# A vision tower with attention and routed experts: the steps of both loops written out, and TensorE's order of work in a step changed

### What does this kernel compute?

```
h = silu(x) @ W_base.T + sigmoid(x[..., None] * bases).flat @ W_spline.T + biases   # embedding
n = layernorm(h); q, k, v = split(n @ w_qkv)
for each chunk of 128 tokens:                           # state S per image and head
    o = (q k^T * decay_mask) v + (q * q_dec) S
    S = blk * S + (k * k_dec)^T v
h = h + o @ w_proj + b_proj
n = layernorm(h); gate = n @ Wg + bg
w = softmax of the two largest gates
out = h + sum over those two experts of w_e * (gelu(n @ W1[e] + b1[e]) @ W2[e] + b2[e])
```

### What does the change do?

Both loops are gone: every step of the 64 groups and of the 92 blocks is written out, and every wait is on a constant. The order inside a step of the group stage changes. On TensorE the embedding of the next group and the projections come directly after the first transpose, and the transpose of h2 and the gate come later; the gate is written into the bank of the projections and outer products (columns 256 to 291 of qkv_ps) instead of the scores' bank, and so waits until k and v have been read from there. On VectorE the choice of experts (gate_experts) is made one step later, ahead of decay_qk, and the spread of h2 (gate_spread) goes behind the masks. On ScalarE the squares and the copy of the embedding go first. The embedding gets a second buffer.

```diff
-        embed_T = sb("embed_T", [P, 2 * CHUNK])
+        embed_T = [sb(f"embed_T{s}", [P, 2 * CHUNK]) for s in range(2)]
...
-        GATE, H = slice(0, TILES * (EXPERTS + 1)), slice(0, TILES * C)
+        GATE, H = slice(2 * CHUNK, 2 * CHUNK + TILES * (EXPERTS + 1)), slice(0, TILES * C)
...
-        def groups(eng, step):
-            lead = 3 * PER
-            loops = (GROUPS - lead) // PER - 1
-            for c in range(lead):
-                step(group(c))
-            with eng.Fori(0, loops) as i:
-                for c in range(lead, lead + PER):
-                    step(group(c, i))
-            for c in range(lead + PER * loops, GROUPS + STAGES - 1):
+        def groups(step):
+            for c in range(GROUPS + STAGES - 1):
                 step(group(c))
...
-        def blocks(eng, step):
...
+        def blocks(step):
+            for c in range(BLOCKS + 2):
                 step(blk(c))
...
             def copy_embed(v):
                 act.wait_ge(embed_ready, v.count(1))
-                if v.back(1).exists:
-
-                    act.wait_ge(kv_ready, v.back(1).count(1))
+                if v.back(2).exists:
+
+                    act.wait_ge(kv_ready, v.back(2).count(1))
...
                 if w.exists:
+                    square_h2(w)
+                if v.exists:
+                    copy_embed(v)
+                if w.exists:
                     copy_h2(w)
-                    square_h2(w)
                 if u.exists:
                     copy_qkv(u)
                 if z.exists:
                     gap_tanh(z)
                 if f.exists:
                     features(f, 0)
-                if v.exists:
-                    copy_embed(v)
...
-            def gate_spread(w):
+            def gate_spread(w, u):
                 mean = gate_sb[:, :, EXPERTS]
+
                 dve.wait_ge(gate_ready, w.count(1))
+                if u.exists:
+                    dve.wait_ge(mid_ready, u.count(1))
...
                 if u.exists:
                     deviations(u)
-                if w.exists:
-                    gate_spread(w)
+                if z.exists:
+                    gate_experts(z)
                 if u.exists:
                     decay_qk(u)
-                if z.exists:
-                    find_member(z)
                 if a.exists:
                     for r in range(4):
                         mask_scores(a, r)
+                if z.exists:
+                    find_member(z)
                 if w.exists:
-                    gate_experts(w)
+                    gate_spread(w, u)
...
-            def gate(w):
+            def gate(w, u):
                 pe.wait_ge(h2_copied, w.count(1))
+                if u.exists:
+                    pe.wait_ge(v_done, u.count(2))
+                    pe.wait_ge(q_dec_done, u.count(2))
...
             def step(t):
                 f, v, u, a, w, z, y = stages(t)
                 if u.exists:
                     turn_h(u)
-                if w.exists:
-                    turn_h2(w, u)
+                if v.exists:
+                    embedding(v)
+                if u.exists:
+                    project_in(u)
                 if y.exists:
                     count_group(y)
-                if u.exists:
-                    project_in(u)
                 if w.exists:
-                    gate(w)
-                if v.exists:
-                    embedding(v, w)
+                    turn_h2(w, v)
                 if a.exists:
-                    scores(a, w, u)
+                    scores(a, u)
+                if w.exists:
+                    gate(w, u)
                 if u.exists:
                     outer(u)
```

More of the change, by code:

```diff
@@ L59, with __init__ @@
 class Turn:
-    def __init__(self, i, c, per, total):
-        self.i, self.c, self.per, self.total = i, c, per, total
+    def __init__(self, c, per, total):
+        self.c, self.per, self.total = c, per, total
     def back(self, n):
-        return Turn(self.i, self.c - n, self.per, self.total)
+        return Turn(self.c - n, self.per, self.total)
     def ahead(self, n):
-        return Turn(self.i, self.c + n, self.per, self.total)
+        return Turn(self.c + n, self.per, self.total)
     @property
     def exists(self):
-        assert self.i is None or self.c >= 0, "peel more steps before the loop"
-        return 0 <= self.c and (self.i is not None or self.c < self.total)
+        return 0 <= self.c < self.total
     @property
@@ L81, in number @@
     def number(self):
-        return self.c if self.i is None else self.i * self.per + self.c
+        return self.c
     @property
     def chunk(self):
-        return self.c // 2 if self.i is None else self.i * (self.per // 2) + self.c // 2
+        return self.c // 2
     def count(self, each, events=None):
[L90 to L93, removed]
+        return each * self.c + (each if events is None else events)
     def nth(self, slots, each):
-        if self.i is None:
-            return each * (self.c // slots + 1)
-        return self.i * (self.per // slots * each) + each * (self.c // slots + 1)
+        return each * (self.c // slots + 1)
 def build_tower(nc, x, front_w, front_scale, front_bias, wqk, wkv, wproj, bproj, slope_cols, slope_rows, slope_keys,
@@ L332, in build_tower, with group @@
         block = ctx.enter_context(nc.Block())
[L334 to L338, removed]
+        def group(c):
+            return Turn(c, PER, GROUPS)
         STAGES = 7
-        def groups(eng, step):
-            lead = 3 * PER
-            loops = (GROUPS - lead) // PER - 1
-            for c in range(lead):
-                step(group(c))
-            with eng.Fori(0, loops) as i:
-                for c in range(lead, lead + PER):
-                    step(group(c, i))
-            for c in range(lead + PER * loops, GROUPS + STAGES - 1):
+        def groups(step):
+            for c in range(GROUPS + STAGES - 1):
                 step(group(c))
@@ L356, in stages, with blk @@
             return [t.back(n) for n in range(STAGES)]
-        def blk(c, i=None):
-            return Turn(i, c, SLOTS, BLOCKS)
-        def blocks(eng, step):
[L362 to L369, removed]
+        def blk(c):
+            return Turn(c, SLOTS, BLOCKS)
+        def blocks(step):
+            for c in range(BLOCKS + 2):
                 step(blk(c))
@@ L396, in load_x @@
                 if f.back(2).exists:
-                    read, = values(sp, f.back(2).count(3))
-                    sp.wait_ge(feat_done, read)
+                    sp.wait_ge(feat_done, f.back(2).count(3))
                 src = x[TILES * two(f):TILES * (two(f) + 1), :, bass.ds(f.chunk * CHUNK, CHUNK)]
@@ L404, in spread_heads @@
             def spread_heads(u):
-                copied, scored = values(sp, u.count(2), u.back(2).count(4))
                 if u.back(2).exists:
-                    sp.wait_ge(scores_ready, scored)
-                sp.wait_ge(qk_copied, copied)
+                    sp.wait_ge(scores_ready, u.back(2).count(4))
+                sp.wait_ge(qk_copied, u.count(2))
                 for r in range(4):
@@ L425, in _ @@
                 sp.dma_start(dst[:], src).then_inc(loaded, 16)
-            groups(sp, step)
+            groups(step)
             sp.dma_start(scratch[NO_BUCKET:NO_BUCKET + GT, :].rearrange("(p b) k -> p (b k)", b=TILES),
@@ L444, in load_block @@
                 if k.back(SLOTS).exists:
-                    past, = values(sp, k.back(SLOTS).nth(2, SENT))
-                    sp.wait_ge(stored[two(k)], past)
+                    sp.wait_ge(stored[two(k)], k.back(SLOTS).nth(2, SENT))
                 sp.dma_start(rows[k.slot][:, :, :].rearrange("p b k -> p (b k)"),
@@ L459, in _ @@
                 load_block(blk(c))
-            blocks(sp, block_step)
+            blocks(block_step)
             for s in range(2):
@@ L486, in find_pair @@
             def find_pair(z):
-                found, members, turned = values(pool, z.count(GATED), z.back(1).count(1), z.back(1).count(1))
-                pool.wait_ge(loaded, ALL_LOADED)
-                pool.wait_ge(gate_step, found)
+                pool.wait_ge(gate_step, z.count(GATED))
                 if z.back(1).exists:
-                    pool.wait_ge(member_done, members)
-                    pool.wait_ge(low_tanh_done, turned)
+                    pool.wait_ge(member_done, z.back(1).count(1))
+                    pool.wait_ge(low_tanh_done, z.back(1).count(1))
                 gp.tensor_scalar(low_key[:, :], low_at[:, :], float(EXPERTS - 1), None, ALU.mult).then_inc(pair_step, 1)
@@ L499, in weigh_pair @@
             def weigh_pair(z):
-                turned, = values(pool, z.count(1))
-                pool.wait_ge(loaded, ALL_LOADED)
-                pool.wait_ge(low_tanh_done, turned)
+                pool.wait_ge(low_tanh_done, z.count(1))
                 for n in range(2):
@@ L510, in number_tokens @@
                 if z.back(PER).exists:
```

(101 more changed lines are left out.)

### Where does the old version spend its time?

The page is one execution under the profiler, slowest core; times in us unless marked ns, Lnnn a source line. Parts: engine busy times, 40 slices in busy tenths (PEclk is TensorE's granted clock), DMA queues, the critical chain, the costliest instruction groups (busy, mean ns, idle before and its releaser), DMA issues. The chain is left out here.

```text
span 1565.1 us, 65067 instructions
## 1 busy us (share of the span) xinstructions
PE 1305.4 (83%) x24796; PEld 913.8 (58%) x24796; DVE 842.4 (54%) x3768; ACT 682.6 (44%) x1911; POOL 858.0 (55%) x1222
## 2 busy tenths in 40 slices
PE   4988988989879888888988988519988888888994
PEld 2776766767657676676766766404444444444542
DVE  2677656657556575564755777603444444444442
ACT  3444333333323343332433343106666666666662
POOL 1255445445344453543545455605777777777777
PEclk9999878778777796785978899659999999999998
DMA  2212212112111121111212221144443344434430
GB/s 65 52 51 54 52 42 51 47 38 55 38 44 46 39 55 38 48 44 37 53 39 52 47 55 35 42 148 131 130 121 114 115 123 120 117 113 122 126 104 1
DMA packets 99965, 109.72 MB, mean 70 GB/s; under 512 B 21952, under 2 KB 71783, under 8 KB 99728
## 3 DMA queue, kind: packets, MB, share of 16 engines
q1 hardware_dynamic: 79760, 88.45, 20.8%
q0 software_dynamic: 19968, 17.66, 4.4%
HBM read 67.48 MB, written 25.39 MB: 59 GB/s over the span
## 5 line engine op out<-in xcount | busy, mean ns | idle before, releaser
L572 POOL DMA_INDIRECT out<-result,rows x368 | 376.3, 1023 | 164.7 <-issue 164.4
L543 POOL DMA_INDIRECT scratch<-sent,dest x256 | 258.6, 1010 | 71.8 <-issue 67.6
L523 POOL TENSOR_TENSOR rstd<-var,minus_half 128x4 f32<-128x4 f32 x64 | 66.5, 1039 | 344.3 <-DVE var L779 344.3
L702 ACT ACTIVATE hidden<-score_ps,weights 128x512 f32<-128x512 f32 x368 | 222.9, 688 | 70.0 <-PE score_ps L1222 70.0
L1222 PE MATMUL score_ps<-x_T,weights 64*128 64x256 f32 x1472 | 185.6, 392 | 50.6 <-ACT x_T L695 50.6
L808 DVE TENSOR_TENSOR probs<-score_ps,decay_mask 128x512 f32<-128x512 f32 x256 | 158.9, 682 | 110.2 <-PE score_ps L1059 110.1
L635 ACT ACTIVATE heads_T<-score_ps 128x256 f32<-128x256 f32 x64 | 24.5, 383 | 386.8 <-PE score_ps L1157 386.8
L976 DVE TENSOR_TENSOR weighted<-front_ps,rows 128x512 f32<-128x512 f32 x92 | 63.6, 691 | 239.4 <-PE front_ps L1244 239.4
L1222 PEld LDWEIGHTS score_ps<-x_T,weights 64*128 64x128 f32 x1472 | 138.2, 188 | 82.7 <-issue 57.2
L1234 PE MATMUL qkv_ps<-hidden,weights 128*64 128x512 f32 x736 | 178.2, 605 | 0.0
L1059 PEld LDWEIGHTS score_ps<-qk_heads 8*64 8x64 f32 x8192 | 120.1, 146 | 43.9 <-issue 23.8
(11 more groups left out here) (150 smaller groups left out, 2327.1 us busy)
## 6 DMA issues: line engine op xcount, KB each, us to landing
weights<-in_bucket_weights SPq DMA_DIRECT2D x92, 388.0 KB, 3.2
xin<-in_x SPq DMA_DIRECT2D x128, 128.0 KB, 2.8
qk_heads<-qk_T SPq DMA_DIRECT2D x256, 64.0 KB
rows<-scratch SPq DMA_DIRECT2D x92, 140.0 KB, 2.1
out<-result,rows POOLq DMA_INDIRECT x368
scratch<-sent,dest POOLq DMA_INDIRECT x256
scratch<-padding_sb SPq DMA_DIRECT2D x29, 140.0 KB, 2.0
padding_sb<-in_padding SPq DMA_DIRECT2D x1, 140.0 KB, 2.3
```

The lines of the kernel that those rows point to most:

```text
L523: gp.tensor_tensor(rstd[two(u)][:, :], var[:, :], minus_half[:, :], ALU.pow).then_inc(rstd_done, 1)
L543: gp.indirect_dma_start(out=scratch[:, :], out_offset=bass.IndirectOffsetOnAxis(ap=dest[two(y)][:, b:b + 1], axis=0), in_=sent[y.slot][:, ...
L572: gp.indirect_dma_start(out=out.rearrange("b t c -> (b t) c"), out_offset=bass.IndirectOffsetOnAxis(ap=ids, axis=0), in_=result[two(k)][:, ...
L702: sc.activation(hidden[two(k)][n][:, :].rearrange("p (q i t) -> p i q t", q=2, i=2), up_ps[:, 2 * (n // 2):2 * (n // 2) + 2, 2 * P * (n % ...
```

### How long did it take before?

| what | value |
|---|---|
| median of 3 runs | 1571.2 us (1568.5 to 1583.22) |
| profiled execution, its own time | 1567.18 us |
| its span | 1565.1 us, 65067 instructions |
| busy: PE / PEld / DVE / ACT / POOL | 1305.4 / 913.8 / 842.4 / 682.6 / 858.0 us |
| 200 to 800 us: PE busy, granted clock | 519.9 us of 600, 0.76 to 0.78 |
| 1100 to 1300 us: PE busy, granted clock | 179.28 us of 200, 1.00 |

### What was predicted before the run?

TensorE was taken to bound the group stage, the first 1005 us. 110 us gained in looped steps, less 16 us elsewhere and a few clock drops, net about 90: 1480 us predicted, 1425 to 1535 in 8 of 10.

### Faster or slower?

The kernel now needs 0.67% more time.

The changed kernel takes 1581.88 us (median of 20 runs, 1573.89 to 1587.25) beside 1572.99 us for the kernel before: ratio 1.0067, 95% interval [1.0044, 1.009]. It is slower, by 0.7%.

What follows compares the result with a forecast made beforehand.

Steps and rivals of the forecast that it cites:

- the loops cost 3.1 us in a step: Group stage: looped steps take 16.2 us, written-out ones 13.1; over 48 looped steps that would be 149 us.
- the choice of experts, put ahead of decay_qk, delays v and so the gate: Group stage: 1.98 us of VectorE work before decay_qk; TensorE's gate starts some 1.5 to 2 us after scores end.
- a step with that wait takes 13.9 us at full clock: Group stage, new order: about 13.9 us a step at full clock, against 16.2 us in the loop.
- the last term, "a few clock drops remain": Group stage: a few falls of TensorE's granted clock stay after the change; no size given, net gain about 90 us.
- the sum of 110 us gained and 16 lost: Group stage: 48 looped steps gain 16.2 - 13.9 us each, 110 us; some 20 others lose 0.8 each, 16 us.
- The way to the other side that the prediction named: Group stage: the new wait halves the clock in most steps; 68 steps at about 17.3 us, 1590 us; slower by over 1%: 0.08.

### Why was the prediction wrong?

The main cause of the outcome: writing out the loops gained what the new order then lost. The old order with the loops written out, and nothing else changed, took 1470.12 us, 0.9352 of the time before; the new order on top of it took 1581.88 us, 1.0067. It lost some 110 us because each step in the middle of the group stage takes 15.6 instead of 14.0 us, and most of that is TensorE's clock: with the wait ahead of the gate filled by products on 128 rows that nothing reads, the changed kernel took 1502.22 us, and the granted clock of its middle 600 us rose from 0.77 to 0.91. The same filling on 8 rows left the clock at 0.79 and the kernel at 1592.15 us, so it is the clock and not the filled time that won those 80 us.

- The prediction said that the loops cost 3.1 us in a step, by an "issue" wait at each iteration's start and a fallen clock, and that 149 us lay there. That the loops cost time was right, the size too large: the run with the loops alone written out gained about 100 us, with steps of 14.0 us and not 13.1. Straight code also stands on "issue", 15 times in 600 us at scores and heads, up to 2.4 us. The Trainium skill (Runtime: NRT & Kernel Launch, Instruction fetch mechanics) says that a taken branch whose target is not in the pages at hand forces a fetch before execution goes on; the waits of 2.56 and 1.53 us at the start of an iteration in the trace before agree with it. It also calls the cost of fetching straight code mostly hidden. That the waits on "issue" in straight code are fetches no run shows; if they are, the 2.4 us here differ from what the Trainium skill says, and the measurement decides.
- The prediction said that the choice of experts, put ahead of decay_qk, delays v and so the gate, which starts 1.5 to 2 us after the scores. That is what the trace shows: 1.98 us of VectorE work forecast there, 1.90 found (511.88 to 513.78), and 54.1 us in 37 waits ahead of the gate between 200 and 800 us, some 1.5 us each.
- The prediction said that a step with that wait takes 13.9 us at full clock. It is 13.1: 6.91 us from the step's opening to the gate, and 6.18 from the gate to the next opening, as the run with the filled wait shows. At full clock the new order would have been hardly slower than the old one (12.95 us from 504.79 to 517.74 in the run with the loops alone written out). So this term was put too high, and it did not cause the miss.
- The step that failed was the last term, "a few clock drops remain", which the sum of 110 us gained and 16 lost turns into a net of 90, so some 4 us in all. The clock fell in every step, around the gate, and the leg from the gate to the next opening took 8.3 to 9.7 us in the 38 steps between 200 and 800 us, 8.6 on average, instead of 6.2. The term measured about 2.4 us a step; filling the wait on 128 rows won back 1.2 of them (15.6 us a step became 14.4), for there too the clock still fell 12 times in 600 us. In the sum's own terms: the 48 steps that had been looped gained 11.8 us and not 110 (759.3 us from the opening at 148.98 to that at 908.32 before, 747.5 us from 166.57 to 914.08 after), and the other steps lost 28 us and not 16.
- The way to the other side that the prediction named, a clock that halves in most steps, was the mechanism of the outcome, at 1582 us where it had put 1590. The outcome lies within 1% of the time before, which had a chance of 0.05, and slower by over 1% had 0.08; both were too small.
- The prediction gave no reason for so small a term. In the first 200 us, before the loop first jumps back, the old order kept a clock of 0.93 with two waits of about 0.75 us a step, beside which a wait of 1.5 us may have looked harmless. But the same stretch held a sign against it: the step from 150.10 to 165.00 us took 14.9 us, with its last 128x256 products at the lower clock (1.22 us) and no wait of TensorE longer than 0.84 us.

```profile
150.10 0.66 PE L1026 MATMUL front_ps<-ident,sent 128*64 128x128 f32 x8 [0.73 <-DVE sent L830]
...
161.92 1.22 PE L1101 MATMUL qkv_ps<-state_mid,decay_diag 128*128 128x256 f32 x2
...
165.00 0.66 PE L1026 MATMUL front_ps<-ident,sent 128*64 128x128 f32 x8 [0.84 <-DVE sent L830]
```

- So the length of the wait was the wrong thing to compare. Filling it with equally long products on 8 rows left the clock at 0.79, although TensorE then stood at most 0.8 us ahead of the gate. The new order sets that wait directly behind the scores, which also work on 8 rows at a time; that they share in the cause is likely but not shown. The Trainium skill (TensorE: Matmul & The Clock Gate, Part 1) says that the clock is set by how busy the engine has lately been; here the stretch with 8-row filling shows 559 us of 600 busy at 0.79, that with 128-row filling 539 us at 0.91, so the profile's busy time does not tell the two apart.
- The lower clock costs time only where TensorE's leg is on the chain that sets the step. With the choice of experts behind decay_qk and the rank behind the heads the kernel took 1475.78 us at a clock of 0.80; one product on 128 rows in that kernel raised the clock to 0.90 and the time fell only to 1463.71 us, as TensorE then waited longer for the masks (20.9 us in 600 instead of 11.0) and the leg up to the gate grew from 5.9 to 6.3 us on average. Putting the choice of experts behind decay_qk alone gave 1561.05 us: the wait only moved, from the gate to the rank.

What stays open: which of the products that the change moved kept the clock up, as far as it was up, in the old order, whose own steps at the lower clock without a long wait are not explained either. The filling on 8 rows shows that filling time is not enough, not where in the step the heavier work has to stand, nor whether the rows in use or the values that pass through them matter; no run moved the embedding or the projections alone. Some 30 of the 110 us lie between the changed kernel with its wait filled on 128 rows (1502.22 us) and the old order with its loops written out (1470.12 us); no run tells what they are made of.

### What carries over to other kernels?

Take two changes apart before the sum is believed: here one gained 100 us and the other lost 110, and together they looked like almost nothing. Split a step into its legs between two engines; a leg that stayed at 6.91 us in most steps, with its neighbour changing between 6.2 and 9.6 us, tells at once which engine's time moved. When work is put off to "the next step", look at what it now stands ahead of in its engine's queue, and where TensorE is left with a wait next to light matmuls, compare the granted clock before and after, not the length of the wait.

### What did the runs show of the hardware that was not expected?

- Work that nothing reads made a kernel faster: two products of 128x256 a step on 128 rows, 1.13 us, took the changed kernel from 1581.88 to 1502.22 us.
- The same products on 8 rows took the same 1.12 us and left the granted clock at 0.79 instead of 0.91: a TensorE that was busy 559 us of 600 ran much of that time at the lower of its two levels (1.2 of 2.4 GHz).
- Code without a jump also has waits on "issue", for nothing that the profile shows: with all loops written out TensorE stood on "issue" at the scores and heads for 20.9 us (12.2 + 8.7) of 600, where in the kernel before the start of an iteration alone had cost 45.2 us (29.5 + 15.7).
